# Layer 2's x transposed through DRAM and VectorE instead of TensorE, in a two-layer graph attention kernel

## The chip, the cores and the metric

The kernel runs on one core of one Trainium2 chip. The metric is the device time of one execution in microseconds. Before the change it is 425.56 us (median of 3 runs, 425.51 to 425.63).

## The reference

x is 2048 x 256, adj 2048 x 2048 (zeros and ones, about 0.8% ones and a full diagonal), W two layers of 256 x 512, all float32. Two layers of graph attention are followed by a residual and a normalisation of rows:

```
for l in 0, 1:
    Wh, Ws = split(x_l @ W[l], 2, axis=-1)
    a      = softmax(Wh @ Ws.T, axis=-1) * adj
    x_l+1  = leaky_relu(a @ Wh + x_l, 0.01)
out = layernorm(x_0 + x_2)
```

## The kernel before

**Tiles.** The 2048 rows are 16 tiles of 128 partitions (T = 16), or 8 pairs (U = 8). The 256 features are K = 2 halves of 128, because TensorE contracts over 128 partitions. The 2048 columns of a row of scores are C = 4 banks of 512. Each float32 operand of a product is split into a rounded high part and the rest, and a product is taken as high x high, high x low and low x high.

**Keys.** The scores Wh @ Ws.T are computed as (x M) x^T with M the product of W's two halves. So each layer first needs x transposed: `transpose_x(l, u)` (TensorE, line 871) turns pair u of x, 256 rows x 256 features, in four 128x128 transposes into a PSUM bank of `tp`; `keys_round` (ScalarE, line 391) rounds the bank into `keys_hi`, `keys_rest` (VectorE, line 579) writes the remainder to `keys_lo`. `queries(l, n)` makes x M, transposed, which `store_y` copies to `yT`, four tiles at a time; `project` makes Wh into `wh`.

**A step.** Each engine has its own list of work in program order, with semaphores between them. In step s of layer l:
- TensorE: `score(l, s)` (line 926), four banks of 128x512 for tile s; bank c needs `masked` of bank c of the step before, since the banks are reused. Then `weigh(l, s - 2)` (line 956), the products of tile s - 2's weights and Wh: first with the high parts, then with the low.
- VectorE (`step`, line 705): `transpose_probs(l, s - 2)`, four 128x512 transposes of 32x32 blocks; the maxima of the four banks with `add_values` and `leaky_relu` of tile s - 3 between them (the latter writes layer 2's x into `x_all`); the negated maximum; then `mask`, four multiplications of the exponentials with adj into `probs`. `probs` is one buffer: bank c's mask waits until the moves of the step before have read bank c.
- ScalarE: rounds the next tile of yT, scales `pv_lo` of tile s - 3, rounds `probsT` of tile s - 2, takes the four exponentials of tile s, issues a quarter of the moves.
- GpSimd: the remainders of the same roundings and an addition.
- SP: `move_quadrants` (line 210), 12 DMAs of 64 KB that rearrange `probs` into `moved` so that transposes of 32x32 blocks give whole transposes, three for each bank as its mask is done; then `load_adj(s + 2)` (line 207), 1 MB; in layer 2 `store_out(s - 4)` behind it (line 223).

The steps from 4 to 13 are a hardware loop of two steps for each iteration on every engine.

**Between the layers.** The two last weights of layer 1 are interleaved with the beginning of layer 2. TensorE's list after score 15 is: transposes of pairs 0 and 1, weigh 13, pairs 2 and 3, weigh 14, pairs 4 and 5, queries 0 and 1, weigh 15, pair 6, queries 2, project 0, pair 7, project 1 and 2, queries 3. ScalarE rounds the keys of pairs 0 and 1 ahead of the exponentials of tile 15, and VectorE makes the rests of the two between its negated maximum and the transposes of tile 14, which stand ahead of mask 15. Pair u needs tiles 2u and 2u + 1 of the new x (`x_next_ready`); a transpose into a bank of `tp` waits for the key rest of two pairs before.

## Time and profile before

| | |
|---|---|
| median of the runs | 425.56 us |
| profiled execution, its own time | 425.95 us |
| its span | 423.9 us |
| TensorE busy | 416.0 us (98%) |
| VectorE busy | 332.9 us (79%) |
| GpSimd busy | 236.1 us (56%) |
| ScalarE busy | 213.5 us (50%) |
| granted TensorE clock, mean | 0.995 |
| DMA | 71.86 MB, 170 GB/s on average |

The busy time of TensorE is that of its matmuls, which overlap one another. The chain of waits follows the work that ended last back to the beginning; 89% of it is TensorE's, mostly the scores (lines 942 to 944) and the weights (lines 976 and 988). VectorE, ScalarE and GpSimd have idle time in each step, and what counts for the end is only what TensorE must wait for. DMA-issuing instructions are not counted as busy; they are seen on SP's and ScalarE's queues in the timeline.

### The profile page before, as it was taken

Reading aid. Unit: us, or ns where it says so; the run is one execution under the profiler, and the core shown is the slowest. Engines: PE = TensorE matmul, PEld = TensorE weight load, DVE = VectorE, ACT = ScalarE, POOL = GpSimd, SP = SyncE. Lnnn points to the kernel's source line nnn. Section 1 sums busy time; section 2 is a strip of 40 time slices with the busy share of each in tenths; the row PEclk is TensorE's granted clock in tenths of the full one; section 3 lists DMA queues with packets and bytes.
Section 4 is the critical chain, followed back from the end, with each engine's and each line's share of the span. In section 5 each row is a group of like instructions: output and inputs, shape, how many; then the busy total and the mean of one; then the engine's idle time right before and its main releaser. Section 6 shows DMA issues by size and latency. Waiting matters only on the chain.

```text
span 423.9 us, 8232 instructions
## 1 busy us (share of the span) xinstructions
PE 416.0 (98%) x2217; PEld 360.0 (85%) x2217; DVE 332.9 (79%) x629; ACT 213.5 (50%) x507; POOL 236.1 (56%) x273
## 2 busy tenths in 40 slices
PE   8999999999999999999999999999999999999994
PEld 7988888888888888888989888888888888888894
DVE  3645989887888888888655589998898989899865
ACT  3533646555454545456443355564646555555560
POOL 2110257756565656665550016786868777777672
PEclk9999999999999999999999999999999999999998
DMA  7902767676666666665420067776766666666401
GB/s 249 244 28 55 207 202 209 200 199 192 198 191 198 188 197 188 192 194 171 113 87 0 24 199 225 202 209 197 218 207 205 196 209 189 211 182 215 141 12 37
DMA packets 37814, 71.86 MB, mean 170 GB/s; under 512 B 12960, under 2 KB 17824, under 8 KB 33696
## 3 DMA queue, kind: packets, MB, share of 16 engines
q1 hardware_dynamic: 31840, 63.47, 50.1%
q10 hardware_dynamic: 5952, 8.13, 7.4%
q8 instruction: 10, 0.16, 0.2%
q14 instruction: 12, 0.10, 0.1%
HBM read 36.96 MB, written 2.10 MB: 92 GB/s over the span
## 4 chain that ended last, share of the span: by engine, by line
PE 89%; DVE 4%; issue 2%; POOL 2%; ACT 1%; ACTq 1%; POOLq 0%; DVEq 0%
PE pv L976 26%; PE pv L988 13%; PE scores L942 13%; PE scores L943 13%; PE scores L944 13%; PE scores L922 2%; PE scores L920 2%; PE scores L921 2%; PE tp L884 2%; DVE bank_max L601 1%; POOL probsT_lo L292 1%; DVE probs L623 1%; PE pv L902 1%; PE tp L992 1%; ACT scores L456 1%
## 5 line engine op out<-in xcount | busy, mean ns | idle before, releaser
L292 POOL TENSOR_TENSOR probsT_lo<-probsT,probsT_hi 128x512 fp32r<-128x512 f32 x124 | 160.6, 1321 | 7.2 <-PE pv L988 4.1
L456 ACT ACTIVATE scores<-scores,neg_max 128x512 f32<-128x512 f32 x128 | 84.4, 659 | 98.5 <-DVE neg_max L606 98.5
L976 PE MATMUL pv<-wh,probsT_hi 128*128 128x512 f32 x496 | 117.8, 390 | 0.0
L976 PEld LDWEIGHTS pv<-wh,probsT_hi 128*128 128x128 f32 x496 | 92.9, 188 | 19.2
L623 DVE TENSOR_TENSOR probs<-scores,adj_sb 128x512 f32<-128x512 f32 x128 | 82.5, 685 | 25.7 <-ACT scores L456 25.7
L284 POOL TENSOR_TENSOR yT_lo<-yT,yT_hi 128x256 fp32r<-128x256 f32 x32 | 24.1, 753 | 140.2 <-ACT yT_hi L418 140.2
L942 PE MATMUL scores<-keys_hi,yT_hi 128*128 128x512 f32 x256 | 100.2, 391 | 0.6 <-DVE probs L623 0.6
L943 PE MATMUL scores<-keys_lo,yT_hi 128*128 128x512 f32 x256 | 100.0, 390 | 0.0
L944 PE MATMUL scores<-keys_hi,yT_lo 128*128 128x512 f32 x256 | 99.6, 389 | 0.0
L601 DVE TENSOR_REDUCE bank_max<-scores 128x1 f32<-128x512 f32 x128 | 86.6, 686 | 15.7 <-PE scores L944 14.3
L640 DVE STREAM_TRANSPOSE probsT<-moved 128x512 f32<-128x512 f32 x124 | 77.0, 678 | 0.1
L437 ACT CAST probsT_hi<-probsT 128x512 fp32r<-128x512 f32 x124 | 68.0, 618 | 2.5 <-DVE probsT L640 2.5
L988 PEld LDWEIGHTS pv<-wh,probsT_lo 128*128 128x128 f32 x512 | 65.6, 191 | 2.4
L988 PE MATMUL pv<-wh,probsT_lo 128*128 128x256 f32 x512 | 66.4, 283 | 0.0
L944 PEld LDWEIGHTS scores<-keys_hi,yT_lo 128*128 128x128 f32 x256 | 48.1, 188 | 10.3
L942 PEld LDWEIGHTS scores<-keys_hi,yT_hi 128*128 128x128 f32 x256 | 48.2, 188 | 10.0 <-issue 0.9
L943 PEld LDWEIGHTS scores<-keys_lo,yT_hi 128*128 128x128 f32 x256 | 48.2, 188 | 8.8
L418 ACT CAST yT_hi<-yT 128x256 fp32r (+1 forms) x32 | 13.0, 407 | 48.1 <-issue 29.1
L297 POOL TENSOR_TENSOR pv_lo<-pv_lo,x_all 128x256 f32<-128x256 f32 x31 | 23.0, 741 | 13.9 <-ACT pv_lo L426 13.8
L456 ACT ACTIVATION_READ_ACCUMULATOR scores<-scores,neg_max 128x1 f32 x128 | 26.1, 204 | 0.0
L426 ACT ACTIVATE pv_lo<-pv,inv_sum 128x256 f32<-128x256 f32 x31 | 14.6, 471 | 12.1 <-PE pv L988 9.8
L588 DVE TENSOR_TENSOR wh<-pv,wh 128x512 fp32r<-128x512 f32 x16 | 11.0, 687 | 12.2 <-ACT wh L398 12.2
(83 smaller groups left out, 364.6 us busy)
## 6 DMA issues: line engine op xcount, KB each, us to landing
adj_sb<-in_adj_dram SPq DMA_DIRECT2D x32, 1024.0 KB, 5.3
moved<-probs SPq DMA_DIRECT2D x372, 64.0 KB, 2.0
moved<-probs ACTq DMA_DIRECT2D x124, 64.0 KB, 2.8
out_dram<-normed SPq DMA_DIRECT2D x16, 128.0 KB, 4.9
x_all<-in_x_dram SPq DMA_DIRECT2D x2, 512.0 KB, 5.6
x_all<-in_x_dram SPq DMA_DIRECT2D x1, 1024.0 KB, 9.0
moved<-in_L_gnn_W_stack_dram SPq DMA_DIRECT2D x3, 256.0 KB, 3.5
moved<-in_L_gnn_W_stack_dram SPq DMA_DIRECT2D x4, 128.0 KB, 9.2
```

The costliest lines, as they stand in the source:

```text
L284: nc.gpsimd.tensor_tensor(yT_lo[:, b, :, :], yT[:, s, :, :], yT_hi[:, b, :, :].bitcast(F32), ALU.subtract).then_inc(yT_split, 1)
L292: nc.gpsimd.tensor_tensor(probsT_lo[:, j, :], probsT[:, j, :], probsT_hi[:, j, :].bitcast(F32), ALU.subtract).then_inc(probsT_split, 1)
L437: nc.scalar.copy(probsT_hi[:, j, :], probsT[:, j, :]).then_inc(probsT_hi_ready, 1)
L456: nc.scalar.activation(scores[:, c, :], scores[:, c, :], ACT.Exp, bias=neg_max[:, b:b + 1], accum_out=bank_sum[:, b, c:c + 1]).then_inc(ex ...
L601: nc.vector.tensor_reduce(bank_max[:, b, c:c + 1], scores[:, c, :], AX_X, ALU.max).then_inc(bank_max_ready, 1)
L623: nc.vector.tensor_tensor(kept, exps, allowed, ALU.mult).then_inc(masked, 1)
L640: nc.vector.transpose(probsT[:, j, :].rearrange("p (i a q) -> p a i q", i=JB, a=A), moved[:, b, :, (j // 2) * D:(j // 2 + 1) * D].rearrang ...
L942: nc.tensor.matmul(dst, yT_hi[:, b, k, :], hi, start=(k == 0), stop=False)
L943: nc.tensor.matmul(dst, yT_hi[:, b, k, :], lo, start=False, stop=False)
L944: mm = nc.tensor.matmul(dst, yT_lo[:, b, k, :], hi, start=False, stop=(k == K - 1))
L976: mm = nc.tensor.matmul(pv[:, b, :], hi, wh[:, m, :], start=m == 0, stop=False)
L988: mm = nc.tensor.matmul(pv[:, b, 0:D], lo, wh[:, m, 0:D], start=False, stop=m == T - 1)
```

## The change

Pairs 0 to 6 of layer 2's x are transposed on VectorE; TensorE keeps pair 7 (`BY_PE`) and all of layer 1's.

- The 256 features are no longer halved as 0-127 and 128-255 but as even and odd (k is now the fast part of the column index), in x, in W's rows and in the M products. TensorE's transposes read every other column, the loads of W put rows 2p and 2p + 1 on partition p, and layer 2's W is read with a stride of two in its rounding and rest (`by_mk`).
- SP stores pair u of x from `x_all` to a DRAM buffer `x_next` (`store_x`, 256 KB, behind `load_adj` of step 2u + 4), and a step later, behind that step's moves and `load_adj`, loads it as four quadrants of 32 partitions (`load_x_quads`), in pieces of 64 columns (256 B), into `x_quads`, which is the memory of `resid`, unused in layer 1. The first of these instructions waits until the store has landed and until VectorE is done with the pair before.
- VectorE waits for the four loads and does two transposes in 32x32 blocks, one for each half of the features, 256 columns each, into `yT`: for pairs 0 to 4 in the steps 6, 8, 10, 12 and 14, between the negated maximum and the mask. For pair 5 the wait stands in step 15 behind its first maximum and the leaky relu of tile 12; its transposes go ahead of the second and the third maximum. For pair 6 wait and transposes stand behind the copies `store_y` 0 and 1 of layer 2.
- In steps 14 and 15 SP's order is moves, `store_x` (pairs 5 and 6), `load_adj`, `load_x_quads`.
- `keys_round` and `keys_rest` of pairs 0 to 6 read `yT`. The first of them waits for all of layer 1's scores. Those of pairs 4 and 5 now stand behind `store_y` 0, and the round of pair 6 is ahead of the scaling of tile 15.
- VectorE's loop over layer 1's steps 4 to 13 is written out; SP's begins at step 6.

The diff, cut:

```diff
+    BY_PE = [list(range(U)), list(range(U - 1, U))]
-    w_dram = W.rearrange("l (k p) c -> l p k c", p=P)
+    w_dram = W.rearrange("l (p k) c -> l p k c", k=K)
+    x_next = nc.dram_tensor("x_next", [N, D], F32, kind="Internal").ap()
+    x_next_dram = x_next.rearrange("(u t p) c -> u p t c", t=2, p=P)
+    x_next_quads = x_next.rearrange("(u n r) (q c) -> u q r n c", u=U, r=BLK, q=A)
...
+        def xT_part(l, u):
+            if u in BY_PE[l]:
+                return by_k(tp[:, u % 2, :]).rearrange("p k (t i) -> p k t i", t=2)
+            return yT[:, 2 * u:2 * u + 2, :, :].rearrange("p t k i -> p k t i")
...
+        x_quads = resid[:, :, :].rearrange("p t c -> p (t c)")
...
+            def store_x(pair):
+                sp.wait_ge(x_next_ready, 2 * pair + 2)
+                sp.dma_start(x_next_dram[pair], x_next_pairs[:, pair, :, :]).then_inc(x_next_stored, 16)
+
+            def load_x_quads(pair):
+                sp.wait_ge(x_next_stored, 16 * pair + 16)
+                if not (isinstance(pair, int) and pair == 0):
+                    sp.wait_ge(x_blocks_ready, 2 * pair)
+                for q in range(A):
+                    sp.dma_start(x_quads[q * BLK:(q + 1) * BLK, :].rearrange("r (n c) -> r n c", c=2 * BLK),
+                                 x_next_quads[pair, q]).then_inc(x_quads_moved, 16)
...
-                with sp.Fori(2, T // 2 - 1) as u:
+                if not last:
+                    for s in range(4, 6):
+                        move_quadrants(l, s, s % 2)
+                        load_adj(s + 2, s % 2)
+                        store_x(0) if s % 2 == 0 else load_x_quads(0)
+                with sp.Fori(2 if last else 3, T // 2 - 1) as u:
                     for b in range(2):
                         move_quadrants(l, 2 * u + b, b)
                         load_adj(2 * u + b + 2, b)
                         if last:
                             store_out(2 * u + b - 4, b)
+                        else:
+                            (load_x_quads if b else store_x)(u - 2)
                 for s in range(T - 2, T):
...
                     else:
+                        store_x(U - 3 if s == T - 2 else U - 2)
                         load_adj(s + 2 - T, s % 2)
+                        load_x_quads(U - 3 if s == T - 2 else U - 2)
...
             def keys_round(l, u):
-                act.wait_ge(xT_ready, l * U + u + 1)
-                nc.scalar.copy(keys_hi[:, :, pair_cols(u)], by_k(tp[:, u % 2, :])).then_inc(keys_hi_ready, 1)
+                if u in BY_PE[l]:
+                    act.wait_ge(xT_ready, xT_count(l, u))
+                else:
+                    act.wait_ge(x_blocks_ready, x_blocks(l, u))
+                if l > 0 and u == 0:
+                    act.wait_ge(scores_ready, C * l * T)
+                nc.scalar.copy(keys_part(keys_hi, u), xT_part(l, u)).then_inc(keys_hi_ready, 1)
...
+            def await_x_quads(pair):
+                dve.wait_ge(x_quads_moved, 16 * A * pair + 16 * A)
+
+            def transpose_x(quads, tiles, e):
+                nc.vector.transpose(
+                    tiles[:, :, e, :].rearrange("p t (a r) -> p t a r", a=A),
+                    quads.rearrange("p (t a r e) -> p e t a r", a=A, r=BLK, e=K)[:, e, :, :, :]
+                ).then_inc(x_blocks_ready, 1)
...
-            def step(l, s, b, values=True, finishing=True, scoring=True):
+            def step(l, s, b, values=True, finishing=True, scoring=True, pair=None):
...
                     negate_max(l, s, b)
+                if pair is not None:
+                    await_x_quads(pair)
+                    for e in range(K):
+                        transpose_x(x_quads, yT_pairs[:, pair, :, :, :], e)
...
+                else:
+                    for t in range(6, T - 2):
+                        step(l, t, t % 2, pair=None if t % 2 else t // 2 - 3)
+                step(l, T - 2, 0, pair=None if last else U - 4)
...
                     leaky_relu(l, T - 4, 0)
+                    await_x_quads(U - 3)
+                    transpose_x(x_quads, yT_pairs[:, U - 3, :, :, :], 0)
                     for c in range(1, C):
                         maximum(l, T - 1, 1, c)
+                        if c == 1:
+                            transpose_x(x_quads, yT_pairs[:, U - 3, :, :, :], 1)
...
                     store_y(l + 1, 1)
+                    await_x_quads(U - 2)
+                    for e in range(K):
+                        transpose_x(x_quads, yT_pairs[:, U - 2, :, :, :], e)
...
                         mm = nc.tensor.transpose(tp[:, u % 2, k * D + i * P:k * D + (i + 1) * P],
-                                                 x_all[:, l, 2 * u + i, k * P:(k + 1) * P], ident[:])
+                                                 x_all[:, l, 2 * u + i, :].rearrange("p (q k) -> p k q", k=K)[:, k, :], ident[:])
...
                 if l < L - 1:
-                    transpose_x(l + 1, 0)
-                    transpose_x(l + 1, 1)
                     weigh(l, T - 3, 1)
-                    transpose_x(l + 1, 2)
-                    transpose_x(l + 1, 3)
                     weigh(l, T - 2, 0)
-                    transpose_x(l + 1, 4)
-                    transpose_x(l + 1, 5)
                     queries(l + 1, 0)
                     queries(l + 1, 1)
                     weigh(l, T - 1, 1)
-                    transpose_x(l + 1, 6)
```

## Rows read from the trace of the kernel before

**Rows 1.** The page, busy time of engines, and groups: idle before, its releaser last.

```profile
PE 416.0 (98%) x2217; PEld 360.0 (85%) x2217; DVE 332.9 (79%) x629; ACT 213.5 (50%) x507; POOL 236.1 (56%) x273
L942 PE MATMUL scores<-keys_hi,yT_hi 128*128 128x512 f32 x256 | 100.2, 391 | 0.6 <-DVE probs L623 0.6
```

**Rows 2.** The timeline, 176 to 198 us: start, us, engine, line, count.

```profile
176.52 2.53 DVE L623 TENSOR_TENSOR probs<-scores,adj_sb 128x512 f32<-128x512 f32 x4 [1.01 <-ACT scores L456]
...
179.97 0.40 PE L942 MATMUL scores<-keys_hi,yT_hi 128*128 128x512 f32 x1
...
185.44 3.79 PE L976 MATMUL pv<-wh,probsT_hi 128*128 128x512 f32 x16
...
187.42 2.64 DVE L623 TENSOR_TENSOR probs<-scores,adj_sb 128x512 f32<-128x512 f32 x4 [0.90 <-ACT scores L456]
...
190.98 0.40 PE L942 MATMUL scores<-keys_hi,yT_hi 128*128 128x512 f32 x1
...
192.43 5.21 POOL L292 TENSOR_TENSOR probsT_lo<-probsT,probsT_hi 128x512 fp32r<-128x512 f32 x4
...
197.37 0.16 DVE L606 TENSOR_REDUCE neg_max<-bank_max 128x1 f32<-128x4 f32 x1
```

**Rows 3.** The timeline of SP's queue: start, us, count of DMAs issued.

```profile
177.24 7.50 SPq L219 DMA_DIRECT2D moved<-probs  x12
184.94 0.43 SPq L208 DMA_DIRECT2D adj_sb<-in_adj_dram  x1
```

**Rows 4.** The chain of waits between the layers, and tile tp: min/median/max ns.

```profile
196.61 0.87 PE tp L884 x8
...
L884 PE MATMUL tp<-ident,x_all x64: 270/272/273, 7.6 to 226.2; 128*128 128x128 f32 x64
```

**Rows 5.** SP in layer 2; landing of the output's stores; page's DMA issues (us to landing).

```profile
311.14 0.42 SPq L208 DMA_DIRECT2D adj_sb<-in_adj_dram  x1
311.82 0.36 SPq L225 DMA_DIRECT2D out_dram<-normed  x1
...
DMA to landing us min/median/max: 1.7/4.9/5.4
...
adj_sb<-in_adj_dram SPq DMA_DIRECT2D x32, 1024.0 KB, 5.3
moved<-probs SPq DMA_DIRECT2D x372, 64.0 KB, 2.0
```

**Rows 6.** DMA of 12 to 16 us; issues of layer 2's W; the engines, clock, DMA share, GB/s.

```profile
DMA packets 2012, 0.93 MB, mean 232 GB/s; under 512 B 1928, under 2 KB 1928, under 8 KB 1928
...
L235 SPq DMA_DIRECT2D moved<-in_L_gnn_W_stack_dram x4: 676/1727/5942, 6.3 to 15.8; - x4
...
186.50:189.50 3.00, 3.00 (x17) 2.53 (x16) 2.10 (x5) 2.79 (x8) 0.82 (x1) 1.00 0.88 345
```

**Rows 7.** VectorE: the page's transposes; its waits from 60 to 200 us (total, times, longest).

```profile
L640 DVE STREAM_TRANSPOSE probsT<-moved 128x512 f32<-128x512 f32 x124 | 77.0, 678 | 0.1
...
DVE bank_max L601 <- PE scores L944: 7.3, 21, 0.7
```

**Rows 8.** The timeline between the layers: ScalarE, VectorE, SP and TensorE.

```profile
200.70 2.21 ACT L437 CAST probsT_hi<-probsT 128x512 fp32r<-128x512 f32 x4
...
201.57 2.48 DVE L623 TENSOR_TENSOR probs<-scores,adj_sb 128x512 f32<-128x512 f32 x4
...
202.29 7.49 SPq L219 DMA_DIRECT2D moved<-probs  x12
...
203.67 3.90 PE L976 MATMUL pv<-wh,probsT_hi 128*128 128x512 f32 x16
...
215.66 3.79 PE L976 MATMUL pv<-wh,probsT_hi 128*128 128x512 f32 x16
```

**Rows 9.** Windows at the end (PE, PEld, DVE, ACT, POOL, clock, DMA); the chain's beginning.

```profile
416.00:420.00 4.00, 2.09 (x18) 1.88 (x16) 2.59 (x7) 0.00 (x0) 1.44 (x3) 1.00 0.10 33
420.00:424.00 4.00, 0.00 (x0) 0.00 (x0) 0.91 (x3) 0.00 (x0) 0.83 (x2) 0.50 0.19 66
...
1.47 2.93 PE tp L992 x6
```

**Rows 10.** The last tile's transposes on TensorE, which read every other column.

```profile
L953 PE MATMUL scores<-ident,probs x16: 281/283/288, 404.7 to 406.5; 128*128 128x128 f32 x16
```

More of the change, by code:

```diff
@@ L113, in gat_resnorm_kernel @@
         xT_ready = sem("xT_ready")
+        x_next_stored = sem("x_next_stored")
+        x_quads_moved = sem("x_quads_moved")
+        x_blocks_ready = sem("x_blocks_ready")
         keys_hi_ready = sem("keys_hi_ready")
@@ L162, in wT_raw, with by_mk, xT_count, x_blocks @@
             return pv[:, h, :] if l == 0 else moved[:, 1, 2 + h, :]
+        yT_pairs = yT[:, :, :, :].rearrange("p (u t) k i -> p u t k i", t=2)
+        x_next_pairs = x_all[:, L - 1, :, :].rearrange("p (u t) c -> p u t c", t=2)
+        def by_mk(l, raw):
+            return raw.rearrange("p (m k n) -> p m k n" if l == 0 else "p (m n k) -> p m k n", m=K, k=K)
         m_halves = [scores[:, 0:2, 0:D], tp[:, 0, :].rearrange("p (k i) -> p k i", k=K)]
+        def xT_count(l, u):
+            return sum(len(BY_PE[i]) for i in range(l)) + BY_PE[l].index(u) + 1
+        def x_blocks(l, u):
+            return 2 * (u + 1)
+        def xT_part(l, u):
+            if u in BY_PE[l]:
+                return by_k(tp[:, u % 2, :]).rearrange("p k (t i) -> p k t i", t=2)
+            return yT[:, 2 * u:2 * u + 2, :, :].rearrange("p t k i -> p k t i")
+        def keys_part(keys, u):
+            return keys[:, :, pair_cols(u)].rearrange("p k (t i) -> p k t i", t=2)
         def y_bank(n, f):
             return scores[:, 2 * (n % 2) + f, :]
+        x_quads = resid[:, :, :].rearrange("p t c -> p (t c)")
         def by_k(bank):
@@ L384, in wT_round @@
                 hi, _ = wT(l, h)
-                nc.scalar.copy(hi, by_k(wT_raw(l, h))).then_inc(wT_hi_ready, 1)
+                nc.scalar.copy(hi.rearrange("p m (k n) -> p m k n", k=K),
+                               by_mk(l, wT_raw(l, h))).then_inc(wT_hi_ready, 1)
             def m_round(l):
@@ L547, in _ @@
                     scale_pv_lo(l, T - 3, 1)
-                    for u in range(2, 6):
-                        keys_round(l + 1, u)
+                    keys_round(l + 1, 2)
+                    keys_round(l + 1, 3)
                     step(l, T + 1, 1, split_next=False, scoring=False)
                     store_y(l + 1, 0)
+                    keys_round(l + 1, 4)
+                    keys_round(l + 1, 5)
                     store_y(l + 1, 1)
+                    keys_round(l + 1, 6)
                     scale_pv_lo(l, T - 1, 1)
-                    keys_round(l + 1, 6)
                     store_y(l + 1, 2)
@@ L569, in wT_rest @@
                 dve.wait_ge(wT_hi_ready, 2 * l + h + 1)
-                hi, lo = wT(l, h)
-                nc.vector.tensor_tensor(lo, by_k(wT_raw(l, h)), hi.bitcast(F32),
+                hi, lo = (a.rearrange("p m (k n) -> p m k n", k=K) for a in wT(l, h))
+                nc.vector.tensor_tensor(lo, by_mk(l, wT_raw(l, h)), hi.bitcast(F32),
                                         ALU.subtract).then_inc(wT_split, 1)
+            def await_x_quads(pair):
[5 more added lines that the diff above has]
+                ).then_inc(x_blocks_ready, 1)
             def m_rest(l):
@@ L769, in _ @@
                 step(l, 3, 1)
+                step(l, 4, 0)
+                step(l, 5, 1)
                 if last:
-                    step(l, 4, 0)
-                    step(l, 5, 1)
-                with dve.Fori(3 if last else 2, T // 2 - 1) as u:
-                    for b in range(2):
-                        step(l, 2 * u + b, b)
-                step(l, T - 2, 0)
+                    with dve.Fori(3, T // 2 - 1) as u:
+                        for b in range(2):
+                            step(l, 2 * u + b, b)
+                else:
+                    for t in range(6, T - 2):
+                        step(l, t, t % 2, pair=None if t % 2 else t // 2 - 3)
+                step(l, T - 2, 0, pair=None if last else U - 4)
                 if last:
@@ L811, in _ @@
                     leaky_relu(l, T - 3, 1)
-                    for u in range(2, 6):
-                        keys_rest(l + 1, u)
+                    keys_rest(l + 1, 2)
+                    keys_rest(l + 1, 3)
                     step(l, T + 1, 1, scoring=False)
                     store_y(l + 1, 0)
+                    keys_rest(l + 1, 4)
+                    keys_rest(l + 1, 5)
                     store_y(l + 1, 1)
+                    await_x_quads(U - 2)
+                    for e in range(K):
+                        transpose_x(x_quads, yT_pairs[:, U - 2, :, :, :], e)
                     keys_rest(l + 1, 6)
@@ L877, in transpose_x @@
                     pe.wait_ge(x_next_ready, (l - 1) * T + 2 * u + 2)
-                if l * U + u >= 2:
+                if u - 2 in BY_PE[l] or u < 2 and l > 0:
                     pe.wait_ge(keys_split, l * U + u - 1)
-                if l > 0 and u == 0:
+                if l > 0 and u == BY_PE[l][0]:
                     pe.wait_ge(m_split, L)
```

5 lines of the change are left out of this document (2 added, 3 removed).

## The prediction, made before the changed kernel was run

> **What bounds the kernel now.** I read the page's busy shares first: TensorE is busy for 416.0 of 423.9 us [rows 1]. The costly groups come next: the matmul that a step's scores begin with lost 0.6 us in the whole run to a mask of VectorE, so TensorE is fed [rows 1]. The timeline of two steps of layer 1 [rows 2] then shows how far it is fed ahead, which this change turns on. I call M the moment when VectorE starts masking a step, S the moment when TensorE starts the next step's scores. M of step 13 is 176.52, S is 179.97, M of step 14 is 187.42, and the next S is 190.98. A step takes 11.0 us (190.98 - 179.97). Scores can start once the first of four masks is done, some 0.7 us after M (2.64 / 4 and a hop). So at step 14 the mask could come 2.9 us later (190.98 - 187.42 - 0.7) before TensorE stands idle. That is all the slack between them.
>
> SP is the other thing to see. Its 12 moves of a step take 7.50 us to issue, from M + 0.7 to M + 8.2, and the load of adj comes at M + 8.4 (184.94) [rows 3]. It works off a list in order.
>
> **What is taken away.** Seven of layer 2's eight pair transposes. Eight transposes (two pairs) take 0.87 us on the path that sets the end [rows 4], so 7 x 0.44 = 3.1 us is the most that the change can give back. They stand in the changeover between the layers, where TensorE has no gap.
>
> **What is added in the loop of layer 1.** A pair's round trip: store by SP at an even step, four loads by SP at the next odd step behind its 12 moves and its adj load, and two block transposes on VectorE in the following even step, between the negated maximum and the mask. VectorE waits there for the loads. I work out when they land, counted from M of the odd step, with step 13 as the model.
> - The adj load is issued at M + 8.4. The closest row for a transfer issued straight behind it is layer 2's store of the output: issued 0.69 us after adj (311.14 and 311.82), it takes 4.9 us to land, against 1.7 us when nothing is ahead of it, and adj itself takes 5.3 us [rows 5]. So what is queued behind adj lands when adj is through: 0.7 + 4.9 = 5.6 us after adj's issue.
> - The loads move 256 KB a pair, like two of those stores, but in pieces of 64 columns, 256 B: 1024 pieces. The nearest row is the load of layer 2's W in 128 B pieces: 1928 small packets in 4 us with the DMA fully busy, alongside other loads [rows 6]. 4 DMAs x 1024 pieces went through between about 12.5 and 19 us, 6.5 us for 4096. By pieces a pair takes 1.6 us, which I take as 1.8; by bytes (0.52 MB in 6.5 us) 3.3 us; at adj's own pace (1 MB within 3.0 us at 345 GB/s) 0.7 us. I take the count of pieces, since the bytes' rate fell with the piece size. The store already holds 0.4 of it, so 5.6 + 1.4 = 7.0 us after adj's issue.
> - SP issues four such DMAs. A move takes it 0.62 us (7.50 / 12), adj 0.43, the quickest W load 0.68 [rows 3, 6]; at 0.6 the last is issued 0.7 + 1.8 = 2.5 us behind adj and would alone land 2 us later, so it isn't the issue that decides. At the W loads' median of 1.73 us it would be 7.9 instead of 7.0.
> So the quadrants land at M + 8.4 + 7.0 = M + 15.4. VectorE's transposes are half the size of the 128x512 ones at 678 ns [rows 7], so two take 0.7 us: the mask starts at M + 16.2 with hops. Now it starts at M + 10.9. VectorE sits idle for 0.90 us there at present, waiting for the first exponential [rows 2], so with quadrants that are already there the transposes would cost nothing.
>
> The next odd step starts late and must be followed on VectorE too. From one mask's start to the next are 10.9 us now (187.42 - 176.52) [rows 2]. In 12 steps VectorE waited 7.3 us for TensorE's banks [rows 7], 0.6 a step; coming late, it finds the banks ready and saves that: 10.3 us, of which 0.9 is the wait for the first exponential. So two steps take 16.2 + 10.3 = 26.5 us where they take 22.0. The first pair (step 6) delays the mask by 16.2 - 10.9 = 5.3 us, the next four (steps 8, 10, 12, 14) by 4.5 each, and of the sum, 23.3, TensorE's slack takes 2.9 once: **20.4 us**. Who waits: everything behind VectorE's wait, namely its mask, SP's and ACT's moves of that step, and TensorE's next scores. ACT, blocked on the masks by its own moves, is free 2.4 us into the next scores, in time to round for the weights, which start at S + 5.5 (185.44). POOL's four splits take 5.21 us [rows 2] and then end near S + 9.6, before the last lows are wanted near S + 10.6.
>
> **The changeover.** Count from S of score 15; M of step 14 is then S - 0.7, since the scores wait for it. SP issues the moves until M + 8.2, the store of pair 5 at M + 8.4, adj at M + 8.9, waits for the store (2.0 us for a 64 KB move [rows 5], 2.6 for 256 KB) and issues the quadrants at M + 11.0. Behind adj they land at M + 8.9 + 7.0 = M + 15.9 = S + 15.2. VectorE waits for them from about S + 6, after the first of step 15's maxima. Two transposes, three maxima and the negation take 2.9: S + 18.1, where it was 6.55 (197.53 - 190.98).
> - Weights of tile 14: they need the exponentials and then the first rounding on ACT, which starts at 200.70 now and takes 0.6: 3.3 us from the negated maximum, less the key rounds that stand between today [rows 8]: S + 21.4. TensorE has nothing after S + 11.1. It ran them from S + 12.7 (203.67).
> - Mask 15: two key rests and the transposes of tile 14, 4.0 us (197.53 to 201.57): S + 22.15. Its moves are landed 9.7 us later (the last issued near 209.2, plus 2.0), transposed and rounded another 1.3 later: S + 33.2. TensorE in the meantime does the weights and two queries, 2 x 5.55, until S + 32.5.
> - The clock: the last stretch, with TensorE idle, has a granted clock of 0.50, where the four us before it have 1.00. At the start, after nothing, six 128x512 matmuls take 2.93 us on the path, 0.49 each [rows 9], where those of the scores follow each other by 0.23 (a step's 24 take 5.47). With the few matmuls behind these six I put the slow stretch at 4.6 us; at half pace it costs 2.3. After 10 us of waiting I book that once: S + 34.8, and this is when the weights of tile 15 begin. They began at S + 24.7 (215.66) [rows 8]. Change: +10.1, and 0.4 less for pair 6's transposes behind them: **+9.7 us**. The first six pairs' savings are inside this difference.
> Pair 6's quadrants land near S + 38.2, when VectorE arrives there, and tile 15's add isn't wanted before S + 41; hidden.
>
> The Trainium skill says of a related thing, in TensorE: Matmul & The Clock Gate (The HAM clock gate), that the engine's default state is the half clock and activity releases it. The trace agrees at both ends (0.50, and the slow first matmuls); the page would also let the shorter loop gaps drop the clock, a rival below.
>
> **Small parts.** The transposes that stay on TensorE read every other column. The strided ones of the last tile last 283 ns where the plain take 272 [rows 4, 10]: 11 ns more for each of 32 at the start, **+0.3 us**; it could be nothing, and at a whole 0.07 us each 2.2. The rounding and rest of keys read SBUF instead of PSUM, in the same shape, under work of TensorE in the changeover: nothing, and 0.1 us each if that cover were gone. VectorE's loop is unrolled: nothing. W's rows keep 1 KB pieces: nothing.
>
> **Sum.** 20.4 + 9.7 + 0.3 = 30.4 us. The profiled execution took 425.95 us (span 423.9), 0.4 above the median of 425.56, so I add to the median: **456 us**.
>
> By the Trainium skill's DMA: Bandwidth & Descriptors (Why small descriptors are slow), a 256-byte piece takes 11 cycles of which 3 are overhead. An estimate from that page: a pair needs 0.8 us where I have 1.8, six waits shrink by 1.0 each, and the time would be 450. The trace's W load, with smaller pieces, is slower than its bytes alone would explain.
>
> **Rivals.**
> - The quadrants are held less, not at all by adj: last issue at adj + 0.7 + 3 x 0.36, landing in 1.7, thus M + 11.9 in the loop. The mask then comes at M + 12.6, two steps take 22.9, and the loop costs 1.7 + 4 x 0.9 - 2.9 = 2.4. In the changeover store and loads land at M + 13.0, weights 15 start at S + 30.3: +5.2. With the 0.3: 433.5 us. For it: the sixteen engines could serve queued DMAs side by side. Against it: the store's 4.9 against 1.7.
> - The pieces cost nothing beyond the store's share: six waits of 1.4 less, 447.5. The other way, by bytes (3.3), 1.5 more each: 465. Both are inside the main case.
> - The clock falls in the loop's gaps too, and stays low through a step: scores take 11 us, the mask comes at S + 12.8 instead of S + 9.6, 3.2 more for four steps: 469. If it only lasts 4.6 us the last bank is ready at S + 7.8 and the mask at S + 9.6, as without it: free.
> - Not slower: the waits on VectorE are covered altogether and the 3.1 us are kept, 422.5. It decides by the landing of pair 5: it would have to be there by about M + 10, and its store isn't issued before M + 8.4. With the least of every row the round trip takes 4.6. It would need the quadrants to be waited for one visit later than I read them.
>
> **How the numbers follow.** Main case 0.70 (447 to 466, likeliest 456). Held less or not at all by adj 0.20 (431 to 446). Low clock in the loop 0.06. Not slower 0.04. The range of 8 in 10 runs from 438 to 467. A measurement of this kernel tells about 0.2% from no change; faster 0.03, same 0.01, slower 0.96.
>
> **What would show it.** VectorE waits of 4 to 6 us put down to the DMA of the quadrants, at five even steps of layer 1, and one near 9 us ahead of step 15's second maximum; steps 6 to 14 taking 26.5 us by twos while steps 0 to 5 and all of layer 2 keep 11.0; TensorE idle of about 2.4, then 4.5 us ahead of the scores of the odd steps, and 10 ahead of the weights of tile 14, with a clock of 0.5 behind it; quadrant loads landing 4 to 6 us after issue. I am wrong if the quadrants are there before the negated maximum, or if TensorE has no gap there.

## The result, and the profile after

The changed kernel takes 455.42 us (median of 4, 453.96 to 456.34), the kernel before beside it 425.58: ratio 1.0695, with an interval of 1.0677 to 1.0713. The profiled execution took 455.89 us, its span is 454.1, against 425.95 and 423.9.

The page of the changed kernel: busy times, the granted clock in fortieths of the span, shares of the chain that ended last, groups (busy, mean ns | idle before, releaser), and DMA issues (median us from issue to landing).

```profile
PE 422.1 (93%) x2189; PEld 362.2 (80%) x2189; DVE 334.2 (74%) x643; ACT 213.9 (47%) x507; POOL 236.6 (52%) x273
...
PEclk9999999999989999898859999999999999999999
...
PE 60%; SPq 11%; DVE 11%; DMA 7%; issue 5%; ACT 3%; POOL 2%; ACTq 1%; DVEq 0%; POOLq 0%
...
L1033 PE MATMUL scores<-keys_hi,yT_hi 128*128 128x512 f32 x256 | 102.7, 401 | 13.9 <-DVE probs L698 13.9
...
L645 DVE STREAM_TRANSPOSE yT<-resid 128x256 f32<-128x256 f32 x14 | 5.5, 424 | 39.3 <-DMA resid<-x_next 39.3
...
adj_sb<-in_adj_dram SPq DMA_DIRECT2D x32, 1024.0 KB, 5.7
...
resid<-x_next SPq DMA_DIRECT2D x28, 64.0 KB, 4.5
```

TensorE was busy 98% of the time [rows 1] and is so 93% now. The scores' first matmul, which had lost 0.6 us to VectorE's mask in the whole run [rows 1], loses 13.9. Behind that stands the transposes' line: the 14 new block transposes cost 5.5 us of VectorE, and 39.3 us of waiting for the quadrants' DMA. SP and the DMA now have 18% of the last chain.

The list of waits has the number and the longest of each:

```profile
DVE yT L645 <- DMA resid<-x_next: 39.3, 6, 10.6
...
PE scores L1033 <- DVE probs L698: 13.9, 7, 3.7
...
PE pv L1067 <- ACT probsT_hi L501: 9.5, 1, 9.5
```

Six waits of VectorE, and two kinds of idle time of TensorE behind them: before the scores, and 9.5 us once before the weights of tile 14. Now the first of the loop's waits, on VectorE's timeline (step 5's mask to step 7's), on SP's queue beside it, and at the end of that stretch of the chain:

```profile
89.20 2.64 DVE L698 TENSOR_TENSOR probs<-scores,adj_sb 128x512 f32<-128x512 f32 x4 [0.90 <-ACT scores L520]
...
99.15 0.16 DVE L681 TENSOR_REDUCE neg_max<-bank_max 128x1 f32<-128x4 f32 x1
...
104.34 0.77 DVE L645 STREAM_TRANSPOSE yT<-resid 128x256 f32<-128x256 f32 x2 [5.03 <-DMA resid<-x_next]
105.03 2.45 DVE L698 TENSOR_TENSOR probs<-scores,adj_sb 128x512 f32<-128x512 f32 x4
```

```profile
89.92 7.49 SPq L255 DMA_DIRECT2D moved<-probs  x12
97.45 0.58 SPq L244 DMA_DIRECT2D adj_sb<-in_adj_dram  x1
98.07 2.00 SPq L269 DMA_DIRECT2D resid<-x_next  x4
```

```profile
99.07 0.51 SPq L269
99.62 4.69 DMA resid<-x_next
104.34 0.07 DVE yT L645
```

From mask to mask are 15.83 us instead of 11.0. Read backwards: the mask stands behind the transposes, these behind a landing 4.69 us after the last of four loads was issued, the loads behind adj, adj behind the twelve moves.

The changeover, TensorE's and VectorE's timelines and PE's windows (start:end, length, PE busy, granted clock, DMA share, GB/s):

```profile
208.81 0.47 PE L1033 MATMUL scores<-keys_hi,yT_hi 128*128 128x512 f32 x1 [2.05 <-DVE probs L698]
...
231.19 6.75 PE L1067 MATMUL pv<-wh,probsT_hi 128*128 128x512 f32 x16 [9.54 <-ACT probsT_hi L501]
...
245.15 3.79 PE L1067 MATMUL pv<-wh,probsT_hi 128*128 128x512 f32 x16
```

```profile
208.01 2.44 DVE L698 TENSOR_TENSOR probs<-scores,adj_sb 128x512 f32<-128x512 f32 x4
...
224.98 0.45 DVE L645 STREAM_TRANSPOSE yT<-resid 128x256 f32<-128x256 f32 x1 [10.59 <-DMA resid<-x_next]
...
227.56 0.16 DVE L681 TENSOR_REDUCE neg_max<-bank_max 128x1 f32<-128x4 f32 x1
...
231.50 2.48 DVE L698 TENSOR_TENSOR probs<-scores,adj_sb 128x512 f32<-128x512 f32 x4
```

```profile
132.00:134.00 2.00, 2.00 (x6) 0.50 0.69 164
134.00:136.00 2.00, 2.00 (x8) 0.77 0.59 142
136.00:138.00 2.00, 2.00 (x11) 1.00 0.47 114
...
224.00:228.00 4.00, 0.00 (x0) 0.50 0.01 1
228.00:232.00 4.00, 0.81 (x2) 0.50 0.00 0
232.00:236.00 4.00, 4.00 (x10) 0.50 0.55 135
236.00:240.00 4.00, 4.00 (x24) 0.84 0.45 109
```

The weights of tile 14 wait 9.54 us and then take 6.75 us for what takes 3.79 a tile later: the clock is at 0.50, which is 1.2 GHz. The first three rows are from the loop, behind a gap of 3.21 us.

Where the 30 us come from, by the start of VectorE's mask of a step in both traces (its line, first piece), worked out from the timelines:

```
step      before   after   later by         step before / after
  0        36.54   37.04       0.50
  5        88.47   89.20       0.73           11.00 / 11.01
  6        99.48  105.03       5.55           11.01 / 15.83
  7       110.48  114.31       3.83           11.00 /  9.28
  8       121.49  130.52       9.03           11.01 / 16.21
  9       132.50  140.42       7.92           11.01 /  9.90
 10       143.50  156.34      12.84           11.00 / 15.92
 11       154.51  165.62      11.11           11.01 /  9.28
 12       165.52  182.32      16.80           11.01 / 16.70
 13       176.52  192.04      15.52           11.00 /  9.72
 14       187.42  208.01      20.59           10.90 / 15.97
 15       201.57  231.50      29.93           14.15 / 23.49
 16       240.78  269.89      29.11           39.21 / 38.39
 17       249.64  279.45      29.81            8.86 /  9.56
 29       379.30  409.10      29.80           11.00 / 11.01
```

On TensorE, the scores of tile 15 come 17.83 us later than before (208.81 against 190.98 [rows 2]); 0.73 of that is there by the mask of step 5, so the loop gives **17.1**. The weights of tile 15 come 29.49 later (245.15 against 215.66 [rows 8]), so the changeover adds **11.7**, of which 0.4 is given back by mask 16. Layer 2's first step adds **0.7**, and all its later steps are equal.

### The profile page after: what moved, and what is told of

It reads as the page before. It is cut to its first block, busy times and chain, and to the rows that moved or that the text cites. A ratio compares the mean times of both kernels' runs of the same rounds, so it can differ in the third digit from the quotient of the medians.

```text
span 454.1 us, 8119 instructions
## 1 busy us (share of the span) xinstructions
PE 422.1 (93%) x2189; PEld 362.2 (80%) x2189; DVE 334.2 (74%) x643; ACT 213.9 (47%) x507; POOL 236.6 (52%) x273
## 4 chain that ended last, share of the span: by engine, by line
PE 60%; SPq 11%; DVE 11%; DMA 7%; issue 5%; ACT 3%; POOL 2%; ACTq 1%; DVEq 0%; POOLq 0%
PE pv L1067 16%; PE scores L1033 9%; PE scores L1034 9%; PE scores L1035 9%; SPq L255 8%; PE pv L1079 8%; DMA resid<-x_next 6%; DVE probs L698 4%; DVE bank_max L676 3%; ACT scores L520 3%; SPq L269 2%; PE scores L1011 2%; PE scores L1013 2%; PE scores L1012 2%; POOL probsT_lo L350 1%
## 5 line engine op out<-in xcount | busy, mean ns | idle before, releaser
L1067 PE MATMUL pv<-wh,probsT_hi 128*128 128x512 f32 x496 | 120.5, 396 | 9.5 <-ACT probsT_hi L501 9.5
L1067 PEld LDWEIGHTS pv<-wh,probsT_hi 128*128 128x128 f32 x496 | 95.0, 192 | 29.7 <-issue 9.7
L1033 PE MATMUL scores<-keys_hi,yT_hi 128*128 128x512 f32 x256 | 102.7, 401 | 13.9 <-DVE probs L698 13.9
L1034 PE MATMUL scores<-keys_lo,yT_hi 128*128 128x512 f32 x256 | 101.7, 397 | 0.0
L1035 PE MATMUL scores<-keys_hi,yT_lo 128*128 128x512 f32 x256 | 101.5, 397 | 0.0
L1033 PEld LDWEIGHTS scores<-keys_hi,yT_hi 128*128 128x128 f32 x256 | 49.4, 193 | 24.8 <-DVE probs L698 11.5
L1035 PEld LDWEIGHTS scores<-keys_hi,yT_lo 128*128 128x128 f32 x256 | 49.1, 192 | 10.8
L1034 PEld LDWEIGHTS scores<-keys_lo,yT_hi 128*128 128x128 f32 x256 | 49.3, 193 | 9.3
L645 DVE STREAM_TRANSPOSE yT<-resid 128x256 f32<-128x256 f32 x14 | 5.5, 424 | 39.3 <-DMA resid<-x_next 39.3
```

Source lines behind the costliest of these rows:

```text
L1033: nc.tensor.matmul(dst, yT_hi[:, b, k, :], hi, start=(k == 0), stop=False)
L1034: nc.tensor.matmul(dst, yT_hi[:, b, k, :], lo, start=False, stop=False)
L1035: mm = nc.tensor.matmul(dst, yT_lo[:, b, k, :], hi, start=False, stop=(k == K - 1))
L1067: mm = nc.tensor.matmul(pv[:, b, :], hi, wh[:, m, :], start=m == 0, stop=False)
```

## The experiments

**One part alone.** The first four ask which part holds the time, and whether the parts add up.

```
 # e1: no store, no load; VectorE transposes the pair of x straight from SBUF,
 # so only the 32x32 blocks of layer 2's x are transposed, not their places
-dve.wait_ge(x_quads_moved, 16 * A * pair + 16 * A)
+dve.wait_ge(x_next_ready, 2 * pair + 2)
-transpose_x(x_quads, yT_pairs[:, pair, :, :, :], e)
+transpose_x(x_pair(pair), yT_pairs[:, pair, :, :, :], e)
```

> The changed kernel without the stores to DRAM and without the loads of the quadrants: VectorE does the same 14 block transposes at the same places, but reads x_all directly (so the values of layer 2's x are not the transposed ones). Theory (VectorE waits in order for quadrants that land late): all of the loss is gone, and the 3.1 us of TensorE's transposes are kept, less the 0.8 us by which the start is longer: 423.3 us. Rival (VectorE's extra work of 14 x 0.4 us, or its place ahead of the mask, costs): 5.5 us come back, 428 to 430 us.

Measured 424.83 us (before 425.53; 0.9987, 0.9976 to 0.9998). VectorE's waits from 60 to 200 us in this kernel:

```profile
DVE bank_max L655 <- PE scores L1014: 7.3, 19, 0.7
DVE probs L677 <- ACT scores L499: 6.3, 7, 0.9
```

The wait for the banks is that of before [rows 7]. That for the exponentials is shorter, where before has

```profile
DVE probs L623 <- ACT scores L456: 11.9, 12, 1.0
```

for the same stretch: in the steps with a pair the transposes fill it. So without the round trip the ten transposes of the loop cost it nothing, and every step from 5 on is 11.0. By mask 16 the kernel leads by 2.21 us, counted from its own mask 5 by 2.34: that is the gain of 3.1, 0.8 short; 0.3 of this is a wait of TensorE for GpSimd's low parts of tile 14's weights, which before doesn't have. In the next step it loses 1.3 (10.19 from mask 16 to 17, where before takes 8.86), so the time is 1.5 above the expected 423.3. I had not expected that loss; it comes back below.

```
 # e2: store and load kept, no transpose of them; TensorE transposes all pairs
-BY_PE = [list(range(U)), list(range(U - 1, U))]
+BY_PE = [list(range(U)), list(range(0, U))]
 # lists of TensorE, ScalarE and VectorE between the layers as before
```

> All pairs of layer 2 are transposed on TensorE again, with the key rounds in the order of before; SP still stores all seven pairs and loads them back as quadrants at the same places of its list, and nobody waits for them (VectorE only ahead of step 3 of layer 2, when they have long landed). Theory (it is the wait, not the traffic): 426.4 us, that is before plus the 0.8 us of the longer start; up to 1 us more where the load of step 14 delays moves. Rival (the traffic and SP's issue time delay the moves of the probabilities): several us per pair, 440 us or more.

Measured 427.00 (before 425.53; 1.0035, 1.002 to 1.005). All steps of layer 1 from 5 on are 11.0, so SP has room for the five DMAs and nobody else is hurt by their traffic. What is left is 1.5 us, of which the changed order of the features alone makes 1.2 (e9). Neither e1 nor e2 is slow; what costs is that VectorE waits for the one behind the other.

```
 # e3: in the loop, each pair one step later; quadrants in two buffers
-step(l, t, t % 2, pair=None if t % 2 else t // 2 - 3)
+step(l, t, t % 2, pair=(t - 7) // 2 if t % 2 and t > 6 else None)
-x_quads = resid[:, :, :].rearrange("p t c -> p (t c)")
+def x_quads(pair): return (normed if pair % 2 else resid)[:, :, :].rearrange(...)
```

> Pairs 0 to 3 are transposed one step later (steps 7, 9, 11, 13, between the negated maximum and the mask), pair 4 in step 15, quadrants in two buffers; stores and loads stay where they are; pairs 5 and 6 as in the changed kernel. Theory: the loop's share of the loss (17.1 us by the masks' times of steps 5 and 14) goes, and the changeover's (11.7) stays, a little smaller as mask 14 is then 2.7 us ahead of need: 436 to 438 us. Rival (256 B pieces behind adj delay the moves, or VectorE is simply too busy): the loop stays above 11.0 us per step and the time above 445 us.

Measured 434.41 (1.0202, 1.0185 to 1.022), 1.6 under the expected band. Its waits for x and TensorE's gap:

```profile
DVE yT L645 <- DMA normed<-x_next: 9.6, 1, 9.6
```

```profile
210.90 5.96 PE L1070 MATMUL pv<-wh,probsT_hi 128*128 128x512 f32 x16 [8.33 <-ACT probsT_hi L501]
```

The five waits of the loop are gone and every step in it is 11.0 again. One wait is left, that of the changeover (step 14 to 15 is 23.36).

```
 # e4: the loop as changed, pairs 5 and 6 on TensorE
-BY_PE = [list(range(U)), list(range(U - 1, U))]
+BY_PE = [list(range(U)), list(range(5, U))]
```

> Pairs 5 and 6 go back to TensorE (its transposes of pair 5 behind weigh 13, of pair 6 behind weigh 15), pairs 0 to 4 as in the changed kernel. Theory: the changeover's wait of 10.6 us on VectorE goes and the loop's stay: 455.4 - 11.7 - 2.0 (five pairs saved there) + 0.4 = 442 to 444 us. Rival (the changeover is late because the loop leaves it late, e.g. by the clock): 450 us or more.

Measured 445.89 (1.0472, 1.045 to 1.0495), 1.9 over the band. The waits:

```profile
DVE yT L643 <- DMA resid<-x_next: 28.2, 5, 6.8
...
PE scores L1024 <- DVE probs L696: 13.8, 7, 3.6
```

The mirror of e3: from step 5 on, steps of 15.8, 9.3, 16.6, 9.9 in the loop, 13.63 from 14 to 15. e3 adds 8.9 us, e4 20.4; together 29.3, beside the 29.8 of the change. That both parts exist and nearly add up is shown. Both kernels also carry the costs at the start and in layer 2's first step, so the sum counts those twice and what the parts leave unexplained is more than the 0.5.

**Why a landing takes 7 us.** Is it adj ahead, or the 256 B pieces?

```
 # e5: quadrants issued ahead of adj in every odd step, and in the changeover
 move_quadrants(l, s, s % 2)
+load_x_quads(pair)
 load_adj(s + 2, s % 2)
-load_x_quads(pair)
```

> SP issues the four loads of quadrants ahead of its adj load in the odd steps (and in steps 14 and 15: store, quadrants, adj); all else as in the changed kernel. Theory (most of the wait is the 1 MB ahead of them in the queue): the quadrants land 2.3 us sooner, near M + 12.8 in place of M + 15.1, at five steps and by 2 us between the layers: 455.4 - 11.5 - 2.2 = 441.7 us. Rival (the pieces or the issue of the loads decide, adj passes beside them): unchanged, 453 to 456 us.

Measured 439.65 (before 425.23; 1.0332, 1.0297 to 1.0367). The page's row of the loads, and VectorE's wait:

```profile
resid<-x_next SPq DMA_DIRECT2D x28, 64.0 KB, 2.0
```

```profile
DVE yT L650 <- DMA resid<-x_next: 22.6, 6, 9.3
```

The time is 2.0 us under the expected 441.7. The same loads land in 2.0 us instead of 4.5, even steps take 12.7 to 13.6 instead of 15.8 to 16.7, and of the 29.8 us over the kernel before 14.4 are left, with an exchange of two lines. The longest wait, the changeover's, stays at 9.3: the pair's store can't be issued before SP's moves are, whatever stands behind it.

The Trainium skill has the rule for this, in DMA: Bandwidth & Descriptors (Two DMAs through the same engine are not ordered): descriptors of one queue on one DMA engine start in order, though they may overlap. The trace agrees, 4.5 us behind adj against 2.0 ahead of it.

```
 # e6: the same bytes in pieces of 1 KB (another order of x)
-x_next_quads = x_next.rearrange("(u n r) (q c) -> u q r n c", u=U, r=BLK, q=A)
+x_next_quads = x_next.rearrange("(u q r t) c -> u q r (t c)", u=U, q=A, r=BLK)
```

> Each of the four loads reads 64 KB in 32 rows of 2 KB in place of 256 rows of 256 B; the quadrants then hold x in another order, so layer 2's x is not the transposed one. Place, order and bytes are as in the changed kernel. Theory (the pieces cost 1.4 us of each wait, as in the sum of the prediction): 455.4 - 6 x 1.4 = 447 us. Rival (adj's landing sets it and small pieces pass within it): 454 to 456 us. Rival (small pieces cost what their bytes took in the load of W, 2.9 us more than long rows): 438 us.

The x that layer 2's scores see is out of order here; the work is the same. Measured 452.39 (1.063, 1.0601 to 1.0659), not 447:

```profile
resid<-x_next SPq DMA_DIRECT2D x28, 64.0 KB, 4.2
```

```profile
DVE yT L645 <- DMA resid<-x_next: 38.7, 6, 10.6
```

Four times fewer pieces, and the landing is 0.3 us earlier, the six waits together 0.6. Over the kernel before it is 27.2 us slower, the changed kernel 29.8. Of these 2.7 the traces give 0.6 to the waits. Three other places are no waits for x: step 13 (9.28 where the changed kernel took 9.72) and the stretch from weights 14 to weights 15 (13.50 for 13.96), 0.4 and 0.5, where TensorE's clock was low for less long, and layer 2's first step (9.13 for 9.56), 0.4, which is looked at below. So the trace gives the pieces 0.1 a wait, and even the whole 2.7 would be 0.5 a wait; the prediction had put 1.4 on them. By the Trainium skill's rule (DMA: Bandwidth & Descriptors, Why small descriptors are slow) the overhead would be 3 of 11 cycles, which is an estimate of 0.2 us on the 0.8 that it gives a pair: nearer the run than my number.

**What the clock costs.**

```
 # e7: TensorE kept at work in the changeover's gap
+pe.wait_ge(m_split, L)          # the last scores of tile 15 are done; the 36 write a spare bank
+for _ in range(36):
+    warm()
 weigh(l, T - 2, 0)
```

> 36 matmuls of 128x512 into a bank that nobody reads stand in TensorE's list ahead of weigh 14, in the 9.5 us in which it waits there (36 x 0.23 = 8.3 us at full pace). Theory (the clock falls in this gap and the weights of tile 14 take 8.5 us in place of 5.55): the granted clock stays near 1, weigh 15 is then bound by its own rounding at 2.3 us earlier than now: 453 us. Rival (the half clock costs nothing since other engines decide): 455.4 us.

Measured 454.25 (1.0688, 1.0669 to 1.0706), 1.3 above the expected 453, which can't be told from the changed kernel's 1.0695. The trace can, by PE's timeline and a window (length, PE busy, clock, DMA share, GB/s):

```profile
218.74 8.35 PE L1083 MATMUL tp<-wh 128*128 128x512 f32 x36
229.66 5.51 PE L1067 MATMUL pv<-wh,probsT_hi 128*128 128x512 f32 x16 [2.56 <-ACT probsT_hi L501]
```

```profile
230.00:234.00 4.00, 4.00 (x12) 0.57 0.46 112
```

The gap before the weights is 2.56 us instead of 9.54, and they take 5.51 instead of 6.75, still not 3.79: the clock was 1.00 while the 36 ran and 0.57 after the 2.56 us of idleness. From weights 14 to weights 15 are 12.71 us instead of 13.96. So the trace gives 1.25 of the 11.7 us to the clock, though the medians are too near to confirm it; that the rest of the slow stretch (5.51 - 3.79 = 1.7) would go too with no gap at all wasn't tried.

**The part that I hadn't priced.** e3 and e4 each save what the other costs, so their two cures go together:

```
 # e8: e3's loop and e4's changeover; pair 4 is transposed behind step 15's negation
-BY_PE = [list(range(U)), list(range(U - 1, U))]
+BY_PE = [list(range(U)), list(range(5, U))]
-step(l, t, t % 2, pair=None if t % 2 else t // 2 - 3)
+step(l, t, t % 2, pair=(t - 7) // 2 if t % 2 and t > 6 else None)
```

> Pairs 0 to 4 on VectorE one step later than in the changed kernel (pair 4 in step 15 behind the negated maximum), with two buffers; pairs 5, 6 and 7 on TensorE. No wait for a DMA is left on VectorE. Theory: 5 x 0.44 = 2.2 us of TensorE's transposes are saved, of which up to 1.3 us goes again in the second step of layer 2, where ScalarE's moves are issued late, and up to 0.8 at the start: 424 to 425.5 us, level with before or a little faster. Rival (the added traffic or VectorE's work costs something of its own): 427 us or more.

Measured 426.61 (1.0029, 1.0014 to 1.0045): all waits for x are gone, and it still isn't faster than before; 424 to 425.5 were expected. In its trace the mask of step 1 is 2.4 us late, and mask 16 to 17 takes 10.48 us. Ahead of the first stands a wait of TensorE for W, 1.4 us, in an execution that was 1.7 us slower than this kernel's median. What the changed order costs as a rule, one kernel tells:

```
 # e9: all pairs on TensorE, no DMAs of x; W's and x's columns in the changed order
 # (it keeps the written-out loop of VectorE and the keys' wait for layer 1's scores)
-w_dram = W.rearrange("l (k p) c -> l p k c", p=P)
+w_dram = W.rearrange("l (p k) c -> l p k c", k=K)
```

> Before's order of work (all pairs on TensorE, no x through DRAM) with the even and odd split of the features in both layers. Theory (W's rows 2p and 2p + 1 land later at the start, by 0.5 to 1.4 us, besides strided transposes at 0.01 us each): 426.3 us, 0.8 to 1.1 above before. Rival (only the strided transposes cost, 0.3 us): 425.6 us.

Measured 426.81 (before 425.61; 1.0037, 1.002 to 1.0053). TensorE's wait for W before its first projections, in this kernel's list of waits from 0 to 40 us, is one that before doesn't have:

```profile
PEld pv L905 <- DMA moved<-in_L_gnn_W_stack_dram: 0.6, 1, 0.6
```

By the medians the order costs 1.2 us. The traces show two places, 0.7 us together by mask 29. At the start the mask of step 0 is 0.9 us late, most of which is made up by step 5 (0.1). Such a wait for W, 0.2 to 1.4 us, stands in every one of the ten kernels with the changed order in layer 1, and in none of the three with the old one (before, e10, e11). From mask 14 to mask 16 it takes 0.4 us more: the transposes of x that read every other column have a median of 283 ns where the plain ones take 272 [rows 4], and 32 of them stand there. In layer 1 nothing needs the order: x of layer 1 is transposed by TensorE in any case, W[0] can keep its old order.

```
 # e10: e8, and layer 1 in the old order
-w_dram = W.rearrange("l (p k) c -> l p k c", k=K)
+w_dram = [W[0].rearrange("(k p) c -> p k c", p=P), W[1].rearrange("(p k) c -> p k c", k=K)]
```

> e8 (pairs 0 to 4 on VectorE a step later, 5 to 7 on TensorE) with layer 1's W and x split in halves as in before, and only layer 2's even and odd. Theory (e8 lost its gain at the start): the start is before's, 1.0 to 1.5 us less than e8's 426.6: 425.2 to 425.6, level with before, as up to 1.3 us of the 2.2 saved goes again in layer 2's second step. Rival (the start isn't what costs): 426.6 us.

Measured 425.11 (0.9989, 0.9979 to 0.9999), against e8's 1.0029: layer 1's order is worth 0.4% here. Last, all seven pairs on VectorE with nobody waiting:

```
 # e11: e10's loop and order; pair 5 waited for after tile 14's last step, ahead of y's store
+                    await_x_quads(U - 3)
+                    for e in range(K):
+                        transpose_x(x_quads(U - 3), yT_pairs[:, U - 3, :, :, :], e)
```

> All seven pairs on VectorE with no wait that holds anyone: pairs 0 to 3 in steps 7, 9, 11, 13, pair 4 in step 15 behind the negated maximum, pair 5 behind the work of tile 14 ahead of the first copy of layer 2's queries, pair 6 as in the changed kernel; two buffers; layer 1 split in halves as in e10. Theory: two pairs more than e10 are taken from TensorE, 2 x 0.44 us: 424.2 us, faster than before by 0.3%. Rival (what TensorE gains between the layers is taken back by the issue of ScalarE's moves in layer 2's first step, as in e10 where masks 16 to 17 took 10.3 us in place of 8.9): 425.1 us, as e10. Rival (pair 5's or 6's quadrants aren't there and VectorE waits again): above 426 us.

Measured 424.27 (before 425.36; 0.9973, 0.9964 to 0.9982), 1.1 us less than the kernel before, and some 31 less than the changed one, with the same DMAs and the same transposes of layer 2's x. VectorE never waits for x. It leads by 1.54 us at mask 16 (0.05 behind at steps 5 to 13, so 1.6 of the 3.1 are gained) and by 0.38 one step later. Of the 1.5 that are missing at mask 16, 0.9 stand on TensorE's timeline, in the weights of tile 14, which now wait for GpSimd:

```profile
208.26 0.74 PE L1086 MATMUL pv<-wh,probsT_lo 128*128 128x256 f32 x4 [0.88 <-POOL probsT_lo L355]
```

That step again. In e1, e8, e10 and e11 the kernels lose 1.2 to 1.6 us between masks 16 and 17. ScalarE's queue shows where; first before, then e1 and the changed kernel, each the last two of its four moves in that step (e11's take 2.40 us, e8's 2.86):

```profile
242.96 1.25 ACTq L471 DMA_DIRECT2D moved<-probs  x2
```

```profile
240.75 2.58 ACTq L514 DMA_DIRECT2D moved<-probs  x2
```

```profile
272.07 1.94 ACTq L535 DMA_DIRECT2D moved<-probs  x2
```

The chain of waits through this step holds the same pieces in all three, and the issue of the last move is the one whose length differs (start, us; before, changed, e1):

```profile
243.60 0.60 ACTq L471
```

```profile
272.72 1.29 ACTq L535
```

```profile
241.40 1.93 ACTq L514
```

It is 0.69 and 1.33 us longer than before's, and the step is 0.70 and 1.33 longer; in e11 it is 1.75, and the step 1.16 longer. So the longer issue is the whole loss of this step in these three.

And the DMA queues in that stretch of the changed kernel, which in the kernel before has neither of these two rows:

```profile
q8 instruction: 1, 0.02, 1.5%
q14 instruction: 1, 0.01, 0.7%
```

In e1, e3, e4, e5, e8, e10, e11 and the changed kernel a packet of the queue "q8 instruction" is in flight during those two issues and they take 1.9 to 2.9 us; in before, e2, e7 and e9, without it, 1.25 to 1.33. Between them stands e6, with the packet and 1.51. The same holds beyond this step: in the thirteen traces 84 such packets were in flight while SP or ScalarE issued moves, and beside 81 of them one issue took 0.86 to 2.39 us, where SP's usually take 0.59; of the some 6250 issues beside no such packet, 4 took over 1 us. That is a close coincidence, not a cause shown by an edit: no run moved a packet alone. The Trainium skill tells in Runtime: NRT & Kernel Launch (Instruction fetch mechanics) that each engine's instructions are fetched by DMA in blocks of 16 KiB and that crossing a block is mostly hidden. The packets agree in size: the profile's page counts ten on q8 with 0.16 MB, in both kernels. If this is what they are, this one wasn't hidden.

## Why the prediction was right, and where its steps missed

Forecast 456, measured 455.4. The mechanism is shown: e3 and e4 take its two halves away one at a time, e5 its main price, e11 all of it. The single terms fit less well than the sum.

- **The landing (M + 15.4).** Quadrants landed at M + 15.1 in step 5 (104.34 - 89.20), 6.9 us after adj's issue where 7.0 was forecast. Its two parts were mis-sized against each other: the pieces, booked at 1.4, are worth 0.1 by e6's trace and at most 0.5 by its median, and adj with what stands ahead of the loads takes the rest: adj itself lands in 5.7 us where it took 5.3 [rows 5]. The premise of the rival "the pieces cost nothing" was nearer the truth than mine, but its 447.5 isn't reached, for e6, with few pieces, takes 452.4. The rival "not held by adj" falls with the changed kernel's waits; e5 makes its premise true and takes 439.65, not 433.5, as SP's moves and the pair's store still stand ahead.
- **Even steps.** 15.8 to 16.7, forecast 16.2 from mask to mask: right.
- **Odd steps.** 9.28 in steps 7 and 11, 9.90 and 9.72 in steps 9 and 13; forecast 10.3. This is the term that failed most, 0.4 to 1.0 in each of four steps, 20.4 forecast for the loop and 17.1 measured. I had let VectorE save only its listed waits for the banks (0.6 of a step [rows 7]). Late, it does a step in 9.28 with one wait of 0.90 in it, so its own work is 8.4 us; the other 2.6 us of an 11.0 us step were slack, of which I had counted 1.5. Part of the rest doesn't show as a wait: the leaky relu takes 0.42 us in the late step 7 (at 111.60) and 1.28 in the same step of before (at 106.48).
- **The changeover, +9.7.** It is +11.3 (11.7 less 0.4). The wait for pair 5 was 10.6 us, forecast about 9: SP's twelve moves, in the timeline of its queue, took 8.43 us there (7.49 at [rows 8]), one of them 1.52 instead of 0.59 with a packet of q8 in flight, so adj was issued at M + 9.8, not M + 8.9, and the quadrants came 7.1 behind it, as forecast. Then weights 14 began at S + 22.4 (forecast 21.4), 15 at S + 36.3 (34.8). The clock at half pace cost 6.75 - 3.79 = 3.0 on the weights, forecast 2.3. Pair 6 was hidden, as said.
- **The clock in the loop.** Given 0.06 as a rival at 469, and "free if short". It does fall: 0.50 at 132 to 134 us, behind a gap of 3.2, then 0.77, then 1.00 again, and the two cycles behind the longer gaps (3.21 and 3.70 us) have the odd steps of 9.90 and 9.72 where the others have 9.28. So it costs about 0.5 us in each of two steps. The Trainium skill's page (TensorE: Matmul & The Clock Gate, The HAM clock gate) would let it fall, and the trace agrees. The length of the gap doesn't decide alone: behind the changed kernel's gap of 2.05 us ahead of score 15 the clock was 0.50 in 210 to 212 us, and in e6 two gaps of 3.27 us, ahead of the scores at 131.16 and at 182.11, differ (PE's windows: length, PE busy, granted clock, DMA share, GB/s):

```profile
134.00:136.00 2.00, 2.00 (x6) 0.52 0.60 145
184.00:186.00 2.00, 2.00 (x10) 1.00 0.79 187
```

Step 9, behind the first of them, takes 9.89 us there, and step 13, behind the second, 9.28.

- **The start, +0.3.** Missed. "W's rows keep 1 KB pieces: nothing" was wrong: the changed order costs 1.2 us by e9's median, and TensorE waits for W. The strided transposes were sized right: their median is 283 ns in the changed kernel too, 11 more than the plain ones.
- **Layer 2's first step.** Priced at nothing, and 0.7 (9.56 against 8.86). Nothing in my reading of before looked at ScalarE's issues there.
- **The most that can be won, 3.1.** e1 shows 2.3 of it before 1.3 is taken back.

Added up: 0.73 + 17.1 + 11.7 - 0.4 + 0.7 = 29.8 against 0.3 + 20.4 + 9.7 = 30.4. The loop was 3.3 too dear, and the changeover, the start and layer 2's first step were 2.8 too cheap; that the time came within 1 us is luck, since these errors met. In the loop and the changeover the path and the waits on it were as forecast.

## What to carry to other kernels

A DMA that an engine waits for is priced by what stands ahead of it on its queue. Here the bytes and pieces hardly counted, and the 1 MB load issued just ahead of it did: exchanging two lines gave 15.4 of 29.8 us back. When the data for a small job goes through DRAM, put the wait one visit later than the first one at which the data could be there (e3, e11) before asking what the transfer costs.

A gain at one place of a long program can be taken back at another: look at the time of one marker in every step, before and after, instead of the total. That table showed the start and layer 2's first step, which the median alone would have hidden in the noise.

## What the runs showed of the hardware that I had not expected

The TensorE clock was at 0.50 after a gap of 3.21 us and low (0.57) after one of 2.56, and in e6 still at 1.00 after one of 3.27. Sixteen matmuls that take 3.79 us took 5.51 behind the gap of 2.56 and 6.75 behind that of 9.54.

The same two moves of ScalarE took 1.25 us to issue in one trace and up to 2.86 in another, with an instruction packet in flight in the second; they were on the path to the next scores. SP's twelve moves took 7.49 us in step 5 and 8.43 in the changeover, where such a packet was in flight too. Beside 81 of 84 such packets one issue of a move was slow. What places those packets, and whether they are the cause, stays open.

Loading W in rows that lie side by side in DRAM instead of 128 apart, with the same 1 KB pieces, went with a wait of TensorE for it of 0.2 to 1.4 us at the start, in ten kernels of ten; without it there was no such wait, in three of three. Why is open too.
